# Cross attention's opening on eight cores: two masks spread by TensorE, constant products on TensorE, another order of loads, and statistics moved

**Profile.** One profiled execution on the slowest core, in us unless ns is written; L12 is line 12 of the kernel. 1 busy time (PEld: TensorE's weight loads), 2 busy tenths in 40 slices (PEclk: granted clock), 3 DMA queues, 4 the chain that ended last, 5 costly groups with the idle time before them and its releaser, 6 DMA issues.

```text
span 173.3 us, 4841 instructions; the slowest of 8 cores (170.8 to 173.3 us)
## 1 busy us (share of the span) xinstructions
PE 148.5 (86%) x1624; PEld 113.6 (66%) x1624; DVE 131.7 (76%) x512; ACT 110.5 (64%) x345; POOL 59.0 (34%) x108
## 2 busy tenths in 40 slices
PE   0669999899999998698779879899999888889993
PEld 0328668677777766466457656668777567679992
DVE  1475867888798885588888799999878746479894
ACT  0353898788988989247763456556598574584540
POOL 0329090452890140530022332247440556520000
PEclk9999999999999999969996999999999999999999
DMA  4699999999100000000000000000000000000011
GB/s 114 138 319 170 236 309 346 292 219 308 72 2 6 0 0 4 2 4 2 0 4 0 6 0 0 0 6 0 4 0 4 0 4 2 2 0 4 0 30 30
DMA packets 5367, 11.42 MB, mean 66 GB/s; under 512 B 608, under 2 KB 3552, under 8 KB 5216
## 3 DMA queue, kind: packets, MB, share of 16 engines
q1 hardware_dynamic: 4336, 10.34, 21.4%
q10 hardware_dynamic: 1008, 0.79, 1.8%
HBM read 10.86 MB, written 0.26 MB: 64 GB/s over the span
## 4 chain that ended last, share of the span: by engine, by line
PE 60%; DVE 18%; issue 8%; ACT 8%; POOL 2%; DMA 2%; DVEq 0%; ACTq 0%; POOLq 0%
PE all_banks L412 9%; PE all_banks L524 6%; PE all_banks L426 6%; PE all_banks L509 5%; PE all_banks L1834 5%; PE all_banks L1848 4%; PE all_banks L491 4%; PE all_banks L845 3%; PE all_banks L872 2%; DMA all_keys_t<-in_ctx_t_dram 2%; PE all_banks L856 2%; PE all_banks L880 2%; DVE attention_k_blocks L1023 1%; PE all_banks L894 1%; PE all_banks L1578 1%
## 5 line engine op out<-in xcount | busy, mean ns | idle before, releaser
L554 ACT ACTIVATE xa_probs<-xa_masked,xa_neg_max 128x257 f32<-128x257 f32 x64 | 31.8, 500 | 2.2 <-DVE xa_neg_max L571 2.2
L571 DVE CUSTOM_DVE_ANT_0 xa_masked<-all_banks,xa_mask 128x257 f32<-128x257 f32 x64 | 24.5, 421 | 8.2 <-PE all_banks L524 8.1
L543 ACT ACTIVATE xa_probs_t<-all_banks 128x512 f32<-128x512 f32 x32 | 18.9, 590 | 10.2 <-PE all_banks L412 9.5
L412 PE MATMUL all_banks<-all_constants,xa_probs 128*128 128x128 f32 x128 | 20.9, 287 | 1.1 <-ACT xa_probs_t L543 1.0
L412 PEld LDWEIGHTS all_banks<-all_constants,xa_probs 128*128 128x128 f32 x128 | 14.6, 147 | 5.2 <-issue 4.4
L426 PE MATMUL all_banks<-all_keys_t,all_matrices 128*128 128x257 f32 x32 | 12.0, 462 | 5.0 <-DMA all_keys_t<-in_ctx_t_dram 5.0
L524 PE MATMUL all_banks<-xa_k_t,xa_q_blocks 32*128 32x257 f32 x128 | 12.5, 462 | 1.9 <-DVE xa_neg_max L571 1.4
L1834 PE MATMUL all_banks<-late_x_t,all_matrices 128*128 128x256 f32 x40 | 11.9, 388 | 0.5 <-ACT moe_gate L1863 0.5
L554 ACT ACTIVATION_READ_ACCUMULATOR xa_probs<-xa_masked,xa_neg_max 128x1 f32 x64 | 12.2, 191 | 0.0
L388 POOL TENSOR_TENSOR xa_own_inv<-xa_inv_den,all_constants 128x512 f32<-128x512 f32 x4 | 4.2, 1050 | 23.0 <-DVE xa_inv_den L709 23.0
L1023 DVE TENSOR_TENSOR attention_k_blocks<-attention_k_t,all_constants 128x1024 f32<-128x1024 f32 x8 | 9.8, 1222 | 1.7 <-ACT attention_k_t L958 1.7
(11 more groups left out here) (244 smaller groups left out, 377.7 us busy)
## 6 DMA issues: line engine op xcount, KB each, us to landing
all_matrices<-in_matrices_dram SPq DMA_DIRECT2D x1, 2756.5 KB, 21.5
all_keys<-in_ctx_rows_dram SPq DMA_DIRECT2D x4, 512.0 KB, 19.4
all_keys_t<-in_ctx_t_dram SPq DMA_DIRECT2D x3, 514.0 KB, 11.2
xa_mask<-in_mask_dram SPq DMA_DIRECT2D x3, 514.0 KB, 15.9
all_keys_t<-in_ctx_t_dram ACTq DMA_DIRECT2D x4, 128.5 KB, 6.6
all_rows<-in_rows_dram SPq DMA_DIRECT2D x1, 384.5 KB, 12.8
xa_mask<-in_mask_dram SPq DMA_DIRECT2D x2, 128.5 KB, 6.2
xa_mask<-in_mask_dram SPq DMA_DIRECT2D x1, 257.0 KB, 9.4
```

The lines of the kernel that those rows point to most:

```text
L412: mm = nc.tensor.transpose(turned[:, at:at + P], probs[s % 2][:, 2 * part + i, c * P:(c + 1) * P], const["identity"])
L543: nc.scalar.activation(probs_t[s % 2][:, 2 * part:2 * part + 2, :, :].rearrange("p i c k -> p (i c k)"), turned, ACT.Copy).then_inc(p_copi ...
L554: last = nc.scalar.activation(probs[s % 2][:, i, :], masked[s % 2][:, i, :], ACT.Exp, bias=neg_max[:, s, i:i + 1], scale=-1.0, accum_out=d ...
L571: nc.vector.tensor_tensor_reduce(masked[s % 2][:, i, :], scores[i][:, 0:KEYS], mask_add[:, s * KEYS:(s + 1) * KEYS], 1.0, BIG, ALU.add, AL ...
```

**Old kernel.**

| what | value |
|---|---|
| median of 3 runs | 174.79 us (174.32 to 175.97) |
| profiled execution | 175.15 us |
| its span, slowest core (core 6) | 173.3 us (cores: 170.8 to 173.3) |
| busy share PE / DVE / ACT / POOL | 86% / 76% / 64% / 34% |
| chain that ended last | PE 60%, DVE 18%, issue 8%, ACT 8%, POOL 2%, DMA 2% |
| granted clock from 4 to 30 us, core 6 | 1.00 in every stretch |
| first matmul, kept waiting by the load of the first keys | starts at 4.95 us |
| end of GpSimd's wait for the load of the second mask | 9.45 us |
| four query spreads on VectorE | 1.13 us together |
| variance of the three other groups, VectorE | 0.17 us |
| DMA share from 8 to 20 us | 0.94 to 1.04 |

**Task.**

```python
def _L0_xattn_ref(x, y, mask, wq, bq, wk, bk, wv, bv, wo, bo):   # 16 heads of 8; y is the context, 257 keys
    q = split_heads(x @ wq.T + bq)
    k = split_heads(y @ wk.T + bk)
    v = split_heads(y @ wv.T + bv)
    scores = jnp.einsum('bhqd,bhkd->bhqk', q, k) / np.sqrt(D_K)
    scores = scores + (1.0 - mask[:, None, None, :]) * -10000.0
    attn = jax.nn.softmax(scores, axis=-1)
    z = jnp.einsum('bhqk,bhkd->bhqd', attn, v)
    z = z.transpose(0, 2, 1, 3).reshape(b, -1, d)
    return z @ wo.T + bo

x = x + _L0_xattn_ref(_layernorm(x, axis=-1), ctx_1024, mask_BxS2_ff1, ...)
x = x + _L0_attn_ref(...)      # self attention
x = x + _L0_ffn_ref(...)       # channel mix
x = x + _L1_xattn_ref(...)     # similarity attention
x = x + _L1_attn_ref(...)      # windowed attention and GELU block
x = x + _L1_ffn_ref(...)       # mixture of experts
```

**Change tried.** Two masks (sequences 0 and 1) are loaded as one row on one partition; TensorE multiplies it by a row of ones into two PSUM banks, and ScalarE turns it into the added term. TensorE also multiplies a tile of ones by itself (`stay_awake`): 8 times before the first keys, twice after the first transposition, twice after the first query product, 4 times after the second key product; nothing reads these products. The loads are issued in another order, fewer of them by ScalarE's queue. The statistics of the other three groups move from step -1 to step 0, two of the four query spreads from the opening to step -1, and GpSimd's power for the other groups behind its four key differences. The fourth block waits once for the remaining loads.

```diff
@@ -260,6 +260,7 @@
 
     GROUP_TOKENS = BG * S
     REST = GROUPS - 1
+    SPREAD_ROWS = 2
...
@@ -311,13 +312,17 @@
         last = after + REST * BG
         return group_at(p, after) if p == last else group_at(p, after + 1) if p <= last else None
 
+    def spread_bank(s):
+
+        return (turned, z)[s]
+
     def diffs_before(s):
 
         return s + 1 if s < BG else BG + s // BG
 
     def masks_before(s):
 
-        return min(s, 2) + 1 if s < BG else 4 + min(s - BG, 1) if s < 2 * BG else 4 + s // BG
+        return 1 if s < BG else 2 + min(s - BG, 1) if s < 2 * BG else 2 + s // BG
 
     def keys_of(s, count=1):
         return keys_t[:, s * KEYS:(s + count) * KEYS].rearrange("p (b k) -> p b k", b=count)
@@ -338,9 +343,10 @@
 
         if step.first:
             norm.rstd_on_gpsimd(pool, 0, shared["minus_half"])
-            for s in range(2):
-                pool.wait_ge(shared["mask_loaded"][s], 16)
-                scale_mask(s, 1)
+            for s in range(BG):
+                if s == SPREAD_ROWS:
+                    pool.wait_ge(shared["mask_loaded"][1], 16)
+                    scale_mask(SPREAD_ROWS, BG - SPREAD_ROWS)
                 pool.wait_ge(shared["keys_t_loaded"][s], 16)
                 subtract_last(s, 1)
 
@@ -348,16 +354,11 @@
             nc.gpsimd.tensor_tensor(norm.rstd[:, 1:GROUPS, 0], norm.variance[:, 1:GROUPS, 0],
                                     shared["minus_half"][:, 0:1].broadcast_to([P, REST]),
                                     ALU.pow).then_inc(norm.rstd_done, REST)
-            pool.wait_ge(shared["mask_loaded"][2], 16)
-            scale_mask(2, 2)
-            for s in range(2, BG):
-                pool.wait_ge(shared["keys_t_loaded"][s], 16)
-                subtract_last(s, 1)
         g = group_at(p, -3)
         if half == 0 and g and g.n >= 1:
 
             if g.n >= 2:
-                pool.wait_ge(shared["mask_loaded"][g.n + 2], 16)
+                pool.wait_ge(shared["mask_loaded"][g.n + 1], 16)
                 scale_mask(g.n * BG, BG)
             pool.wait_ge(shared["keys_t_loaded"][BG + g.n - 1], 16)
             if g.n >= 2:
@@ -368,7 +369,7 @@
             for n in range(1, GROUPS):
                 if n == 2:
 
-                    pool.wait_ge(shared["mask_loaded"][3], 16)
+                    pool.wait_ge(shared["mask_loaded"][2], 16)
                     scale_mask(BG, 1)
                     scale_mask(BG + 1, BG - 1)
                 mine = slice(n * BG, (n + 1) * BG)
@@ -426,14 +427,31 @@
             nc.tensor.matmul(key_bank[:, 0:KEYS], weight("xa_k"), keys_t[:, s * KEYS:(s + 1) * KEYS],
                              start=True, stop=True).then_inc(k_product, 1)
 
+        def spread_mask(s):
+
+            nc.tensor.matmul(spread_bank(s)[:, 0:KEYS], shared["ones"][0:1, 0:P],
+                             shared["mask_row"][0:1, s * KEYS:(s + 1) * KEYS], start=True, stop=True).then_inc(mask_spread, 1)
+
+        def stay_awake(bank, count):
+
+            for i in range(count):
+                nc.tensor.matmul(bank[:, 0:P], shared["ones"][:, 0:P], shared["ones"][:, 0:P], start=True, stop=True)
+
         if step.first:
+            pe.wait_ge(shared["minus_half_set"], 3)
+            stay_awake(z, 8)
             key(0)
+            pe.wait_ge(shared["mask_loaded"][0], 16)
+            for s in range(SPREAD_ROWS):
+                spread_mask(s)
 
             pe.wait_ge(shared["params"], 16)
             pe.wait_ge(xn_done, 1)
             nc.tensor.transpose(front[:, 0:P], xn[:, 0, :], const["identity"]).then_inc(xn_turned, 1)
+            stay_awake(scores[NHG - 1], 2)
             pe.wait_ge(xn_copied, 1)
             nc.tensor.matmul(front[:, P:2 * P], weight("xa_q"), xn_t[:, 0:P], start=True, stop=True).then_inc(q_product, 1)
+            stay_awake(scores[NHG - 1], 2)
         if half == 0 and 1 <= p <= B:
 
             pe.wait_ge(v_copied, p)
@@ -526,6 +544,9 @@
             mm.then_inc(scored, 1)
         if half == 1 and p < 0:
             key(p + 3)
+        if half == 1 and p == -2:
+            pe.wait_ge(mask_scaled, SPREAD_ROWS)
+            stay_awake(turned, 4)
         if half == 1 and p == TURN_REST:
             pe.wait_ge(xn_done, GROUPS)
             for n in range(1, GROUPS):
@@ -543,6 +564,11 @@
             nc.scalar.activation(probs_t[s % 2][:, 2 * part:2 * part + 2, :, :].rearrange("p i c k -> p (i c k)"),
                                  turned, ACT.Copy).then_inc(p_copied, 1)
 
+        if step.first:
+            for s in range(SPREAD_ROWS):
+                act.wait_ge(mask_spread, s + 1)
+                nc.scalar.activation(mask_add[:, s * KEYS:(s + 1) * KEYS], spread_bank(s)[:, 0:KEYS], ACT.Identity,
+                                     bias=shared["masked_out"][:, 0:1], scale=-10000.0).then_inc(mask_scaled, 1)
         if 0 <= p < B:
             copy_turned(p, half)
         s = p + 1
@@ -565,7 +591,10 @@
 
             if i == 0:
                 dve.wait_ge(scored, s + 1)
-                dve.wait_ge(mask_ready, masks_before(s))
+                if s < SPREAD_ROWS:
+                    dve.wait_ge(mask_scaled, s + 1)
+                else:
+                    dve.wait_ge(mask_ready, masks_before(s))
                 if s >= 2:
                     dve.wait_ge(exped, 2 * (s - 1))
             nc.vector.tensor_tensor_reduce(masked[s % 2][:, i, :], scores[i][:, 0:KEYS],
@@ -633,7 +662,7 @@
             nc.vector.tensor_copy(xn_t[:, 0:P], front[:, 0:P]).then_inc(xn_copied, 1)
             copy_key(0)
             dve.wait_ge(q_product, 1)
-            for b in range(BG):
+            for b in range(BG // 2):
                 spread_query(b)
 
         collapsing = group_at(p, 5)
@@ -671,6 +700,20 @@
             if scored_now:
                 maximum(s, 2)
                 maximum(s, 3)
+            if p == -1:
+                for b in range(BG // 2, BG):
+                    spread_query(b)
+            if p == TURN_REST:
+
+                dve.wait_ge(shared["x_rest_loaded"], 16)
+                for n in range(1, GROUPS):
+                    nc.vector.bn_stats(rest_parts[:, n - 1, :], x[:, n * D:(n + 1) * D]).then_inc(norm.parts_done, 1)
+                for n in range(1, GROUPS):
+                    dve.wait_ge(norm.parts_done, n + 1)
+                    nc.vector.bn_aggr(norm.moments[:, n, :], rest_parts[:, n - 1, :]).then_inc(norm.moments_done, 1)
+                dve.wait_ge(norm.moments_done, GROUPS)
+                nc.vector.tensor_scalar(norm.variance[:, 1:GROUPS, 0], norm.moments[:, 1:GROUPS, 1], LN_EPS, None,
+                                        ALU.add).then_inc(norm.variance_done, REST)
             if p == QUERY_REST:
                 dve.wait_ge(q_product, 2)
                 nc.vector.tensor_scalar(q_t[:, :, :].rearrange("p b q -> p (b q)"), z[:, 0:REST * P],
@@ -691,17 +734,6 @@
                 if g.n == REST:
                     normalise(g.n)
                 add_last(g.n)
-            if p == -1:
-
-                dve.wait_ge(shared["x_rest_loaded"], 16)
-                for n in range(1, GROUPS):
-                    nc.vector.bn_stats(rest_parts[:, n - 1, :], x[:, n * D:(n + 1) * D]).then_inc(norm.parts_done, 1)
-                for n in range(1, GROUPS):
-                    dve.wait_ge(norm.parts_done, n + 1)
-                    nc.vector.bn_aggr(norm.moments[:, n, :], rest_parts[:, n - 1, :]).then_inc(norm.moments_done, 1)
-                dve.wait_ge(norm.moments_done, GROUPS)
-                nc.vector.tensor_scalar(norm.variance[:, 1:GROUPS, 0], norm.moments[:, 1:GROUPS, 1], LN_EPS, None,
-                                        ALU.add).then_inc(norm.variance_done, REST)
             g = group_at(p, 4)
             if g:
                 mine = slice(g.n * BG, (g.n + 1) * BG)
@@ -1428,6 +1460,7 @@
     def vector(dve, step):
         if step.first:
             dve.wait_ge(last_loaded, 16 * BG)
+            dve.wait_ge(shared["rest_loaded"], shared["rest_count"])
         g = step.group(NORMED)
         if g:
             norm.rows_on_vector(dve, xn[:, g.n, :], x, g.n).then_inc(xn_done, 1)
@@ -1915,11 +1948,13 @@
         distance_bias = mem.sbuf("distance_bias", [P, H, S])
         minus_half = mem.sbuf("minus_half", [P, 2])
         table_probe = mem.sbuf("table_probe", [P, 1])
+        ones = mem.sbuf("ones", [P, P])
+        masked_out = mem.sbuf("masked_out", [P, 1])
         keys_t = mem.sbuf("keys_t", [P, B * KEYS])
         keys = [mem.sbuf(f"keys{i}", [P, BG, CHUNKS, D]) for i in range(GROUPS)]
         last_key = mem.sbuf("last_key", [P, GROUPS, D])
         KEY_PIECES = [(s, 1) for s in range(BG)] + [(n * BG, BG) for n in range(1, GROUPS)]
-        MASK_PIECES = [(0, 1), (1, 1), (2, 2)] + [(n * BG, BG) for n in range(1, GROUPS)]
+        MASK_PIECES = [(0, 2), (2, 2)] + [(n * BG, BG) for n in range(1, GROUPS)]
         keys_t_loaded = [mem.sem(f"keys_t_loaded{i}") for i in range(len(KEY_PIECES))]
```

(41 more changed lines are left out.)

**After the run.** Change in run time: +1.9%.

The changed kernel took 179.06 us (median of 6 runs, 177.44 to 181.73), the kernel before 174.84 us (6 runs, 174.09 to 175.97). The ratio is 1.019, 95% interval 1.0144 to 1.0237: slower by 1.9%. The other four runs here lie between 177.44 and 179.17 us.

What follows compares the result with a forecast made beforehand. The prediction took TensorE to bound the kernel from 20 us on, with the change acting before that; transpositions at 16.1 instead of 18.64 us gave a lead carried to the end: 174.8 - 2.5 = 172.3 us, range 171.0 to 174.2.

Steps and rivals of the forecast that it cites:

- the moved statistics and the power: Ahead of the group transpositions: statistics of 0.67, 0.30 and 0.17 us and GpSimd's 0.86 us power, paid for by faster earlier work.
- the forecast gain: Over the whole kernel: 2.5 us less, from 174.8 to 172.3 us, won in the opening and carried to the end.
- the start: Opening: constant products from about 1 us bring full rate; first scores 0.5 us earlier, their product 0.6 us shorter.
- The clock: Opening: constant products at the start and in later gaps should keep key, query and score products at full rate.
- the case in which the clock rises nowhere: Opening: two spread products at half rate delay 1.4 us, moved statistics add 1.2 us: 175.5 us; slower was given 0.04.
- The sum: Opening: first maximum about 1.1 us earlier, transpositions at 16.1 instead of 18.64 us, lead carried on: 174.8 - 2.5 = 172.3 us.
- The transpositions of the other groups: Opening, after maxima, copies, moved statistics and power: put at about 16.1 us instead of 18.64 us.
- the second scores: Opening, ahead of the moved statistics: these score products were to end about 2.1 us earlier.

**Why the prediction was wrong.**

**The main cause.** 172.3 us was forecast, in a range of 171.0 to 174.2; the change made the kernel slower by 1.9%, to 179.06 us (four of six runs 177.44 to 179.17). The moved statistics end in a power on GpSimd, which was put behind its small key differences and thus directly ahead of the second group's 1.89 us difference. VectorE and GpSimd then start together. The failed step is here: the forecast priced the moved statistics and the power, and had no term for what GpSimd's next instruction does to the normalisation that follows them. The three normalisations took 2.34 us on all eight cores instead of the 0.85 us of the core it had read, TensorE idled 3.00 us, and after that its clock was granted at 1.2 of 2.4 GHz for three to four us on seven of eight cores. With the loads of before, making GpSimd wait with that difference until the normalisation was done took the time from 179.68 to 175.86 us, 3.8 us for one wait. It took the fall of the clock behind the gap away on all eight cores. What was left, 175.86 us and a ratio of 1.0034 (0.9994 to 1.0074) to the kernel before, is still no gain: the forecast gain is missing too, and that goes back to a second failed step, the start. In this kernel's profile the four cores whose first score products ran at half rate took 172.3 to 173.1 us, the four at full rate 169.7 to 171.3 us.

**The stall.** The page "SBUF — State Buffer" of the Trainium skill says under "Who interferes with whom" that VectorE and GpSimd share a pair of ports, that a `tensor_scalar` in a two-port mode contends with GpSimd, and that the later one blocks until the other's instruction ends. The traces agree: GpSimd's difference ran from 15.97 to 17.86 us, the first normalisation started 0.14 us after it and took 1.83 instead of 0.33 us, and the other two ran from 17.87 us on at their usual length; in which mode they ran no row shows. It could have been seen before the change: there core 2 has

```profile
16.42 2.43 DVE L238 TENSOR_SCALAR xa_xn<-all_x,norm_xa_moments,norm_xa_rstd 128x128 f32<-128x128 f32 x3
16.81 1.96 POOL L335 TENSOR_TENSOR xa_ctx_diff<-all_keys_t 128x1024 f32<-128x1024 f32 x1 [1.44 <-DMA all_keys_t<-in_ctx_t_dram]
```

in its timeline, and cores 1, 3, 4 and 7 took 1.42 to 2.24 us, while cores 0, 5 and 6 took 0.85 us. The change made a collision that five cores had into one that all have, directly behind the power. The forecast rested on rows of one core, one that hadn't.

**The clock.** The forecast took it that, once up, the rate stays up. It did not. With 12 more constant products in the gap and the stall left in, the clock stayed at 1.00 on all eight cores and the fourth scores came 3.4 to 3.5 us after the transpositions instead of about 5.1 us. So at this place the idle time brought the clock down, not the constant products. The kernel before idled up to 2.15 us at the same place without a fall. The page "TensorE: Matmul & The Clock Gate" of the Trainium skill says under "What's actually happening" that an idle array goes back to 1.2 GHz; the traces agree, with the granted clock at 0.57 of full over 19 to 23 us on the slowest core. It is not the whole account of the clock, though: in the kernels with eight constant products at the start it fell on five of 40 cores near 8 us, after a wait of only 0.60 to 1.30 us for the first keys, and whether that wait is the cause no run shows.

**The start.** The forecast gave full rate from the constant products to every core, and first scores at 7.65 us. In five kernels with eight such products ahead of the keys (the changed one and four variants of it), 16 of 40 cores ran their first score products at half rate: 11 had not reached the full rate by then, and the five named above had reached it and fallen back. There the first scores started at 9.2 to 11.6 us, against 7.5 to 8.6 us on any core before the change. The slowest core sets the time, and each of the five profiles had three or four such cores. A part of the price is the two mask products in TensorE's queue, 2.07 us at half rate and 1.13 us at full rate. The forecast named the mask products only for the case in which the clock rises nowhere, and priced that case with the moved statistics at 175.5 us. Even at full rate the first scores started at 7.8 us or later.

**The sum.** The transpositions of the other groups were put at 16.1 us. With the stall away and eight constant products they came at 16.4 to 17.7 us on the cores at full rate, 0.3 to 1.6 us later than forecast; 1.13 us of mask products stand in the queue ahead, which the sum had at nothing. With the stall they came at 17.9 to 18.7 us on the cores at full rate. The forecast had the second scores end about 2.1 us earlier; on the five cores at full rate it was 0.8 to 1.7 us (1.3 us on the slowest, 12.0 against 13.3 us), and on the other three they ended later than before.

**What held.** The products at full rate did move the opening: without the stall and with eight constant products, cores at full rate started the fourth scores at 19.8 to 21.1 us, against 22.1 to 22.8 us before. The lead or lag at the last score products is carried to the end: from the last score products to the end of the span it is 108.0 to 109.9 us before and 108.0 to 110.2 us after. And the order of the loads, which the forecast gave no term, mattered little: putting it back left the time at 179.68 us. With GpSimd's difference held back and 14 constant products at the start, all cores reach full rate and the time is 174.85 us, a ratio of 0.9988 (0.9956 to 1.002) to the kernel before. That is no gain; the likely reason is that the products that secure the rate hold the first scores back to 9.3 to 10.6 us.

**What stays open.** Near 42 us four cores of the changed kernel have gaps of 0.61 to 2.80 us in the middle of a run of TensorE's products, for which the profile names no wait (before: 1.04 and 0.76 us on two cores, near 33 us). On core 7 the gap of 2.80 us went with a granted clock of 0.51 from 43 to 50 us. These gaps add to single cores. The traces hold a candidate: at each of these six gaps, and at the four of the kernel with 14 constant products, a DMA transfer of kind `instruction` of 16 KB ended 1.3 to 1.7 us before the products went on. For core 7 between 40 and 43 us the DMA view has

```profile
q8 instruction: 1, 0.02, 4.2%
```

and this transfer took 2.03 us, to 42.73 us; the gap ended at 44.07 us. Cores without a gap have such transfers too, so late delivery of instructions fits and is not shown. Five runs of 180.13 to 182.45 us (two of the changed kernel, two with GpSimd's difference held until the normalisation was done, one with that and without constant products) each had a single core 2.0 to 8.4 us behind the next; only one of them was profiled, the one with this gap, so what made the others is open. All five had the new order of the loads, so its part in them is open too. Why the eight products reach the full rate on one core and not on the next is open as well: late keys go with it on some, but on others the first key product started at 4.6 us and the rate stayed low.

**What to carry to other kernels.**

When work is moved on one engine, look at what the instruction that releases it also releases: here GpSimd's next instruction started 0.14 us ahead of the VectorE work that it had just freed, and stopped it for 1.45 us. Look for such a pair on all cores of the trace before, not on the slowest alone. On eight cores a step has to hold on every core: count the cores on which it holds, and price TensorE's queue at half rate for those on which it doesn't.

**What the runs showed of the hardware.**

- A normalisation of VectorE from SBUF to SBUF, 0.86 us for three, took 2.34 us beside a GpSimd difference of 1.89 us, on every core of every kernel in which the two met right behind the power.
- TensorE's granted clock fell to 1.2 GHz on 15 of 16 cores that idled 3.00 us ahead of the group transpositions, for three to four us as a rule, and there on none that idled 1.5 us (2.15 us at most before the change) or ran constant products in the gap. At the start it fell at 7.3 to 8.6 us on five of 40 cores, after 0.60 to 1.30 us of waiting for the first keys.
- Eight constant products (3.4 to 3.8 us) ahead of the first keys left 11 of 40 cores at half rate in the mask products; fourteen (5.0 to 6.3 us) left none of 8.
- Until its first rise the granted clock reads 1.00 while the products take double their time (mask products 2.07 against 1.13 us); only the durations tell the rate there.
